# Two graphs per round in a four-layer graph network: wider products, fp32r parts, a reordered third layer

**Profile.** One profiled execution on the slowest core, in us unless ns is written; L12 is line 12 of the kernel. 1 busy time (PEld: TensorE's weight loads), 2 busy tenths in 40 slices (PEclk: granted clock), 3 DMA queues, 4 the chain that ended last, 5 costly groups with the idle time before them and its releaser, 6 DMA issues.

```text
span 2879.9 us, 74551 instructions
## 1 busy us (share of the span) xinstructions
PE 2744.9 (95%) x23682; PEld 2493.5 (87%) x23809; DVE 2285.2 (79%) x9428; ACT 2282.6 (79%) x7177; POOL 1786.2 (62%) x4512
## 2 busy tenths in 40 slices
PE   4999999999999999999999999999999999999985
PEld 3889889889889889888889889888888889888884
DVE  5688888888888888888888888888888888888874
ACT  4788888888888888888888888888888888888872
POOL 4566666666666666666666666666666666666652
PEclk9999999999999999999999999999999999999996
DMA  3000000000000000000000000000000000000000
GB/s 107 5 13 13 17 13 13 16 13 12 16 13 13 16 13 13 16 12 13 16 12 13 16 12 13 16 12 13 16 13 13 16 13 13 16 13 13 14 7 8
DMA packets 43398, 44.96 MB, mean 16 GB/s; under 512 B 4864, under 2 KB 42496, under 8 KB 42880
## 3 DMA queue, kind: packets, MB, share of 16 engines
q1 hardware_dynamic: 42864, 39.15, 4.3%
q10 hardware_dynamic: 144, 1.05, 0.1%
HBM read 23.40 MB, written 16.78 MB: 14 GB/s over the span
## 4 chain that ended last, share of the span: by engine, by line
PE 93%; DVE 3%; issue 2%; ACT 1%; POOL 1%; another core or an unknown queue 0%; DVEq 0%; POOLq 0%
PE pB L1031 14%; PE pA L950 12%; PE pB L1014 9%; PE pB L1068 8%; PE pE L950 6%; PE pF L935 5%; PE pC L1068 4%; PE pC L950 3%; PE pF L950 3%; PE pB L950 3%; PE pA L935 3%; PE pC L1058 3%; PE pF L1127 3%; PE pA L1108 2%; PE pE L1148 2%; PE pE L940 2%
## 5 line engine op out<-in xcount | busy, mean ns | idle before, releaser
L1031 PE MATMUL pB<-wout_high,B_h_high 128*128 128x258 f32 x1024 | 326.3, 319 | 3.0 <-DVE B_h_low L749 1.8
L615 ACT ACTIVATE F_s_t<-F_s_t,F_m 128x128 f32<-128x128 f32 x1024 | 327.6, 405 | 0.0
L1031 PE MATMUL pB<-wout_high,B_h_low 128*128 128x258 f32 x1024 | 290.0, 283 | 0.0
L1031 PE MATMUL pB<-wout_low,B_h_high 128*128 128x258 f32 x1024 | 289.4, 283 | 0.0
L1014 PE MATMUL pB<-attnT,whs 128*128 128x128 f32 x2048 | 286.1, 283 | 0.7 <-ACT attnT L543 0.7
L1014 PEld LDWEIGHTS pB<-attnT,whs 128*128 128x128 f32 x2048 | 251.1, 193 | 16.2 <-ACT attnT L543 1.1
L1031 PEld LDWEIGHTS pB<-wout_high,B_h_high 128*128 128x128 f32 x1024 | 193.8, 189 | 25.3 <-issue 21.2
L950 PE MATMUL pA<-wh_high,A_hT_high 128*128 128x512 f32 x512 | 212.1, 414 | 0.0
L607 ACT ACTIVATE D_q_t<-pB,bq_c 128x128 f32<-128x128 f32 x256 | 80.1, 364 | 161.8 <-PE pB L1068 161.8
L536 ACT ACTIVATE A_l<-A_l,A_m 128x128 f32<-128x128 f32 x512 | 198.2, 396 | 5.2 <-DVE A_m L763 5.1
L950 PE MATMUL pA<-wh_low,A_hT_high 128*128 128x512 f32 x512 | 201.2, 393 | 0.0
(11 more groups left out here) (244 smaller groups left out, 11337.9 us busy)
## 6 DMA issues: line engine op xcount, KB each, us to landing
xs<-in_x SPq DMA_DIRECT2D x128, 128.0 KB, 2.0
out_x<-xs SPq DMA_DIRECT2D x128, 128.0 KB, 1.7
a_b<-in_a_heads ACTq DMA_DIRECT2D x1, 1024.0 KB, 4.1
wh_w<-in_w_heads SPq DMA_DIRECT2D x2, 512.0 KB, 6.7
wout_w<-in_w_out SPq DMA_DIRECT2D x1, 1024.0 KB, 5.9
w_w<-in_w SPq DMA_DIRECT2D x2, 256.0 KB, 5.9
wij_w<-in_wijT SPq DMA_DIRECT2D x1, 512.0 KB, 5.9
aout_b<-in_a_out SPq DMA_DIRECT2D x1, 256.0 KB, 6.1
```

The lines of the kernel that those rows point to most:

```text
L615: last = act.activation(F_s[:, h, :], F_s[:, h, :], ACT.Exp, scale=-1.0, bias=F_m[:, h:h + 1])
L1031: last = pe.matmul(pB[:, 0, 0:D + 2], a, w[:, k, :], start=(k == 0 and i == 0), stop=(k == KH - 1 and i == 2))
```

**Timings so far.**

| | before |
|---|---|
| median of 3 runs | 2881.07 us |
| span of the profiled execution | 2879.9 us |
| TensorE matmul busy | 2744.9 us (95%) |
| TensorE weight load busy | 2493.5 us (87%) |
| VectorE busy | 2285.2 us (79%) |
| ScalarE busy | 2282.6 us (79%) |
| GpSimd busy | 1786.2 us (62%) |
| chain that ended last | TensorE 93%, VectorE 3%, issue 2% |

**Task.**

```python
# first: graph attention, 4 heads, then a second attention, a feed-forward part and a layernorm
Wh = einsum('bnf,hfo->bhno', x, W); f1 = Wh . a[:, :O]; f2 = Wh . a[:, O:]
e = leaky(f1[..., None] + f2[..., None, :], 0.01); e = where(adj > 0, e, -1e9)
h = elu(softmax(e) @ Wh);  out = elu(gat(h, W_out, a_out))
y = relu(out @ w1 + b1) @ w2 + b2 + out;  y = layernorm(y) * gamma + beta
# second: attention with 8 heads of 32, masked by adj
q = h @ Wq.T + bq; k = h @ Wk.T + bk; v = h @ Wv.T + bv
out = softmax(where(adj, q k^T / sqrt(32), -inf)) v @ Wo.T + bo
# third: sums over neighbours
out = deg * (x @ Wi.T + b) + adj @ (x @ Wj.T)
# fourth: graph attention with one head of 128, slope 0.2, concatenated with its h
```

**Modification.** A round handles two graphs (a pair, G = 2, W = 256 columns). Chains have no fixed stage any more: each step in an order list carries its own distance in rounds (`E_left.0:8` works on the pair eight rounds back). `xs` has 8 slots of two graphs (before: 8 slots of one). The stored parts of the change:

- q, k, the hidden layer and the first logits become fp32r parts with the weights stationary and 256 columns (both graphs) moving.
- High parts of `relu(layernorm(x))` are made straight from PSUM; the low parts of A and D move from GpSimd to VectorE, that of the hidden layer's input is new there.
- The first attention's logits come out transposed from the product; GpSimd builds two fp32r operands of them, and the bf16 three-part transpose is gone.
- Third layer: `x @ [Wj, Wi]` first, 512 columns for a graph, then the adjacency product on both graphs at once; before, the adjacency product came first and fed both.
- Weights before splitting share memory with work tiles. All order lists are new.

```diff
-            for i in range(GRAPHS + len(CHAINS) - 1):
+            plan = [(name, int(k)) for name, k in (step.split(":") for step in order)]
+            for i in range(PAIRS + max(k for name, k in plan)):
...
-            return xs[:, g % SLOTS, :]
+            return xs[:, (g // G) % PAIR_SLOTS, g % G, :]
...
+            for p in range(PAIRS - PAIR_SLOTS):
+                store(p)
+                sp.wait_ge(stored, 16 * (p + 1))
+                sp.wait_ge(x_loaded, 16 * (p + PAIR_SLOTS))
+                load(p + PAIR_SLOTS)
...
+            def split_transposed(dst, w_hl, hl):
+                for c in range(K):
+                    last = split_product(dst[:, c * W:(c + 1) * W],
+                                         [(*(w[:, k, c * P:(c + 1) * P] for w in w_hl),
+                                           *(t[:, k * W:(k + 1) * W] for t in hl)) for k in range(K)])
+                return last
...
-                project(pA[:, 0, 0:P], A_hT, wa_w).then_inc(S["A_f"], 1)
+                split_product(pA[:, 0, 0:W], [(*(w[:, k, :] for w in wa_hl), *(t[:, k * W:(k + 1) * W] for t in A_hT))
+                                              for k in range(K)]).then_inc(S["A_f"], 1)
...
-                pe.matmul(pA[:, 0, :], A_f1T[:, :], A_f2T[:, :, :].rearrange("r h m -> r (h m)"), start=True, stop=True)\
-                    .then_inc(S["A_s"], 1)
+                pe.matmul(pA[:, s, :], A_left[:, s * P:(s + 1) * P], A_right[:, s, :, :].rearrange("r h m -> r (h m)"),
+                          start=True, stop=True).then_inc(S["A_s"], 1)
...
-                transposed_product(pC[:, 0:D], w1_w, C_hT).then_inc(S["C_hid"], 1)
+                split_transposed(pC, w1_hl, C_hT_hl).then_inc(S["C_hid"], 1)
...
-                transposed_product(pB[:, 1, 0:D], wq_w, D_hT).then_inc(S["D_q"], 1)
+                split_transposed(pB[:, 1, :], wq_hl, D_hT).then_inc(S["D_q"], 1)
...
-                for c in range(K):
-                    for i, h in enumerate(E_hl):
-                        last = pe.matmul(pE[:, c * D:(c + 1) * D], h[:, c * P:(c + 1) * P], adj_deg[:, :],
-                                         start=(i == 0), stop=(i == 1))
-                last.then_inc(S["E_ah"], 1)
+                transposes(pE, E_z_t).then_inc(S["E_zT"], 1)
...
+                split_project(pE[:, :], E_hT, s, wij_hl).then_inc(S["E_m"], 1)
...
+                for i, t in enumerate(E_mj):
+                    last = pe.matmul(pE[:, :], adjT[:, :], t[:, :, :].rearrange("p g d -> p (g d)"),
+                                     start=(i == 0), stop=(i == 1))
+                last.then_inc(S["E_am"], 1)
...
+            def relu_low(chain, hl, scores):
+                def step(p):
+                    done(dve, chain + "_high", p)
+                    dve.scalar_tensor_tensor(out=hl[1][:, :], in0=scores, scalar=0.0, in1=hl[0][:, :].bitcast(F32),
+                                             op0=ALU.max, op1=ALU.subtract).then_inc(S[chain + "_low"], 1)
...
+                dve.scalar_tensor_tensor(out=slot(g), in0=pE[:, 0:D], scalar=deg[:, 0:1], in1=slot(g),
+                                         op0=ALU.mult, op1=ALU.add).then_inc(S["E_mi"], 1)
...
+                for h in range(H0):
+                    last = pool.tensor_scalar(A_right[:, :, h, :], f, right_keep[:, h:h + 1], right_ones[:, h:h + 1],
+                                              ALU.mult, ALU.add)
+                last.then_inc(S["A_fright"], 1)
```

More of the change, by code:

```diff
@@ L69, in gnn_stack @@
     P = 128
-    assert N == P and D == 2 * P
+    assert N == P and D == 2 * P and GRAPHS % 2 == 0
+    PAIRS = GRAPHS // 2
     K = D // P
+    G = 2
+    W = G * P
     H0 = w_heads.shape[0]
@@ L197, in gnn_stack @@
+        wq_w = E_z_t
+        wo_w = E_h3T[:, :].rearrange("p (k d) -> p k d", k=K)
+        wij_w = F_s_t[:, :, :].rearrange("p (k a) m -> p k (a m)", k=K)
+        products = D_v_t
         pA = ps("pA", [P, 2, 512])
@@ L221, in slot, with pair_slot, done, both @@
         def slot(g):
-            return xs[:, g % SLOTS, :]
[L224 to L244, removed]
+            return xs[:, (g // G) % PAIR_SLOTS, g % G, :]
+        def pair_slot(p):
+            return xs[:, p % PAIR_SLOTS, :, :]
+        def done(eng, name, n):
+            eng.wait_ge(S[name], n + 1)
+        def both(eng, name, p):
+            eng.wait_ge(S[name], G * p + G)
+        def before(eng, name, n):
+            if n > 0:
+                eng.wait_ge(S[name], n)
+        def beside(eng, name, n, last):
+            if 0 <= n < last:
+                eng.wait_ge(S[name], n + 1)
         def rounds(eng, order, steps, weights=None):
+            plan = [(name, int(k)) for name, k in (step.split(":") for step in order)]
             def one(i):
-                for name in order:
-                    g = i - CHAINS.index(name[0])
-                    if not isinstance(g, int) or 0 <= g < GRAPHS:
+                for name, k in plan:
+                    g = i - k
+                    if 0 <= g < PAIRS:
                         if weights and (name, g) in weights:
@@ L255, in one, with of_graph @@
                         steps[name](g)
-            for i in range(GRAPHS + len(CHAINS) - 1):
+            for i in range(PAIRS + max(k for name, k in plan)):
                 one(i)
+        def of_graph(make):
+            return [lambda p, s=s: make(G * p + s, p, s) for s in range(G)]
         def wide(row):
@@ L372, in other_low @@
[L372 removed]
+                                   ALU.subtract).then_inc(wout_lows, 1)
+            def other_low(some):
                 def make():
[L375 to L388 removed]
@@ L503, in relu_copy @@
-            def relu_copy(after, signal, dst, src):
-                def step(g):
-                    done(act, after, g)
-                    act.activation(dst, src, ACT.Relu).then_inc(S[signal], 1)
-                return step
-            def copy(after, signal, dst, src):
-                def step(g):
-                    done(act, after, g)
-                    act.activation(dst, src, ACT.Copy).then_inc(S[signal], 1)
-                return step
-            def A_whc_hi(g):
+                    for i in some:
+                        w, (high, low) = other_splits[i - 1]
+                        act.wait_ge(weights_loaded, LOADED)
+                        act.activation(flat(high), flat(w), ACT.Copy).then_inc(other_highs, 1)
@@ new lines, in other_high, with copy, step, A_fround @@
+                return make
+            def copy(after, signal, dst, src, func=ACT.Copy):
+                def step(p):
+                    done(act, after, p)
+                    act.activation(dst, src, func).then_inc(S[signal], 1)
+                return step
+            def A_fround(p):
+                done(act, "A_f", p)
+                before(act, "A_fright", p)
+                before(act, "A_fleft", p)
+                act.activation(A_f_t[:, :], pA[:, 0, 0:W], ACT.Copy).then_inc(S["A_fround"], 1)
@@ new lines, in A_exp, with A_attn @@
+            def A_exp(g, p, s):
+                done(act, "A_max", g)
+                for h in range(H0):
+                    last = act.activation(A_l[:, s, h, :], A_l[:, s, h, :], ACT.Exp, scale=-1.0, bias=A_m[:, s, h:h + 1],
+                                          accum_out=A_sum[:, s, h:h + 1])
+                last.then_inc(S["A_exp"], 1)
+            def A_attn(g, p, s):
+                done(act, "A_pT", g)
+                before(act, "B_ol", g - G + 1)
+                before(act, "B_oh", g - G + 1)
+                act.activation(attnT[:, s, :, :].rearrange("p h m -> p (h m)"), pA[:, s, :], ACT.Copy)\
+                    .then_inc(S["A_attn"], 1)
@@ new lines, in B_high, with step, B_whc @@
+            def B_high(part, cols):
+                def step(g, p, s):
+                    done(act, "B_h" + part, g)
+                    before(act, "B_wh", g)
+                    act.activation(B_hl_t[0][:, cols], B_e[:, cols], ACT.Copy).then_inc(S["B_high" + part], 1)
+                return of_graph(step)
+            def B_whc(g, p, s):
+                done(act, "B_wh", g)
+                before(act, "C_o", p)
+                act.activation(wh2[:, s, :], pB[:, 0, 0:D + 2], ACT.Copy).then_inc(S["B_whc"], 1)
@@ new lines, in E_mjhigh, with E_hc, pair @@
+            def E_mjhigh(g, p, s):
+                done(act, "E_m", g)
+                act.activation(E_mj[0][:, s, :], pE[:, D:2 * D], ACT.Copy).then_inc(S["E_mjhigh"], 1)
+            def E_hc(p):
+                done(act, "E_h", p)
+                before(act, "E_right", p)
+                act.activation(E_h_t[:, :, :].rearrange("p g d -> p (g d)"), pE[:, 0:G * (F3 + 2)], ACT.Copy)\
+                    .then_inc(S["E_hc"], 1)
+            def pair(name, steps):
+                return {f"{name}.{s}": step for s, step in enumerate(steps)}
@@ new lines, in w3_dots, with x_there, step @@
```

(142 more changed lines are left out.)

1276 lines of the change are left out of this document (614 added, 662 removed).

**Predicted.** TensorE was taken to bound the kernel, saving 1.2 to 1.4 us per graph: 40.5 us a pair, plus 0.5 us for the slot wait. 64 x 41.0 = 2624, plus 160 at the ends: 2785 us, range 2700 to 2865.

**After the run.** Change in run time: -4.0%.

The changed kernel takes 2767.65 us (median of 4 runs, 2762.69 to 2773.31) against 2882.26 us before: ratio 0.9603, 95% interval 0.9589 to 0.9618. It is 3.97% faster, some 115 us. The forecast was 2785 us within 2700 to 2865.

What follows compares the result with a forecast made beforehand.

Steps and rivals of the forecast that it cites:

- TensorE bounds the kernel: Mid-kernel TensorE, busy 490.2 of 500 us, stays the bound; 1.2 to 1.4 us less per graph, 40.5 us a pair.
- the hidden layer, q and k: On TensorE, these fp32 products, 2.7 us per graph, become fp32r parts of 0.71 us each: 0.5 us less.
- the third layer: On TensorE, 14 units of 256 columns instead of 16, but an extra transpose: 0.1 to 0.3 us.
- the first logits: On TensorE, two fp32 products (0.45) against six parts per pair (0.35), and their bf16 transpose (0.1) goes.
- "about 0.3 us" for fewer and shared steps: On TensorE, two logit transposes shared by two graphs and fewer fp32/fp32r changes: about 0.3 us per graph, estimated.
- fp32r in place of fp32: In the hidden layer, q and k on TensorE, fp32r parts of 256 columns save 0.5 us per graph.
- The wait for the slot: A new pair's statistics on VectorE wait for store and reload of the pair eight before: 0.5 us added per pair.
- VectorE stays near 17 us per graph: VectorE gains low parts and scaled sums, wider operations save about as much: near 17 us per graph, 85% of a round.
- The forecast's other side: Slot wait and single buffers make VectorE's in-order queue the bound: 43 us a pair, 2920 us; chance of slower 0.09.
- The ends: Filling and draining the pipeline, some 117 us before, grow by some 40 us with twice the work per step: 160 us.

**Why the prediction was right, and which terms were off.**

**The outcome.** The forecast was 2785 us, 2767.65 us was measured, ratio 0.9603. The main cause is less time on TensorE per graph. Without the wait described below, a round of two graphs takes 39.5 us and one of a single graph took 21.6, so a graph needs 19.75 us where it needed 21.6: 1.85 us less, 237 us over 128 graphs. Over half of that was given back: 38 us to longer ends (155 us against 117) and 95 us to a wait for memory slots, which a kernel with one slot more does not have (2673.09 us). The two leave 104 us of the 115 that were measured; the rest is within what rounds read from a trace and medians of different runs allow.

**TensorE bounds the kernel: right, the gain undersized.** The forecast took the time to be TensorE's, and the change to save it 1.2 to 1.4 us per graph; 1.85 us came. By the starts of the products, the hidden layer, q and k went from 2.6 to 2.2 us per graph (forecast 0.5 less, came 0.4), the third layer from 2.1 to 1.9 (0.1 to 0.3 forecast, 0.2 came), the first logits from 0.44 to 0.39 with their 0.12 us transpose gone. The term that the forecast had too small, "about 0.3 us" for fewer and shared steps, is the seam of the round, the short steps that hang on each other. Transposing the second logits, making them, and the second layer's scores took 1.58 us per graph, with a wait for VectorE in it. With pairs, they take 0.84 us per graph (1.02 us for one transpose, two logits and one score step, plus 0.66 for the other score step, halved). That is 0.74 us of the 1.85. The order is part of it: with nine slots, putting the logits back behind their transpose cost 40 us, and the same 0.31 us wait returned. Order alone was no way out for single graphs: two exchanges tried there made it 2.3% and 2.7% slower. That the whole of the 0.74 us is owed to the halved frequency and to the order is read from the traces, not shown by a run; 0.3 us of the 1.85 is spread over many steps and not assigned. The new form of the third layer was not run apart either. Seen another way, TensorE stood idle for 9.8 of 500 us before, 0.42 us per graph, and with nine slots for none of 500 us: some 0.4 us of the 1.85 are idle time gone, and the wait in the seam is most of it.

**fp32r in place of fp32: right.** The forecast gave the hidden layer, q and k 0.5 us per graph for it. With nine slots, fp32 products of 128 columns in those three layers cost 80 us more (2752.89 against 2673.09 us); they used the high parts alone, and the making of the low parts stayed. Their rounds were 1.16 us longer, 0.58 us per graph. That the pair is needed for it was not worked out in the forecast but is shown: the same fp32r parts in products of 128 columns start every 0.11 us, where 256 columns start every 0.12. Twelve such products, a layer of one graph, are 1.3 us, more than the 0.90 us of the fp32 form, and the kernel with them took 2912.87 us, longer than the kernel before.

**The wait for the slot: right mechanism, size off by more than a factor of three.** The forecast named the wait of a new pair's statistics for the store and the reload of its slot and gave it 0.5 us per pair, without a working. VectorE waited 130.3 us in all for the load, and the mean round was 41.20 us where 39.5 is undisturbed: 1.7 us per pair, and 95 us over the 56 pairs that take a reloaded slot. The runs agree: a ninth slot took 2767.65 to 2673.09 us, and moving the one waiting step later in VectorE's queue took it to 2683.60 us. So the slot wait alone cost 95 us, nearly as much as the whole change gained.

In the main the price comes from the slower transfers. A store took 2.1 to 4.5 us to land (median 2.1), a load 2.5 us and more (median 2.7). In 18 of 38 rounds the reloaded data was there 4.7 to 4.9 us after VectorE's last work on the old pair; VectorE waited some 1.5 us, and the round stayed at 39.6 to 39.9 us. In the other 20 it was there after 5.1 to 7.2 us. VectorE runs its queue in order, and a copy that TensorE needs stands three places behind, so TensorE then stood for 1.4 or 2.6 us, and the round took 41.1 to 43.9 us. Two things added to the delay: that copy itself grows when it is late, and behind some of the gaps TensorE's granted clock fell (both below).

**VectorE stays near 17 us per graph: right.** It is busy for 414 of 500 us in the middle, 17.1 us per graph at a round of 41.2 (17.6 before). The forecast's other side was that its queue becomes the bound at 43 us a pair. Eight of 38 rounds took 43.8 to 43.9 us, but the mean was 41.20. With the waiting step only four steps earlier in its queue, rounds averaged 46.6 us and the kernel took 3079.85 us, so the danger was real and the order had little room.

**The ends: right for their growth, and luck in the total.** The forecast took the ends, what a run takes beyond its rounds, from 117 us to some 160. From runs on half the graphs they are 117 us for the kernel before and 155 us for pairs with nine slots. Beside 64 mean rounds of 41.2 us the changed kernel has only 131 us left. Two things make up the difference to 155: its first eight pairs reload no slot and pay no wait (8 x 1.7 = 14 us), and the runs on half the graphs give a round of 39.34 us where the middle of the trace has 39.5 (10 us over 64). The forecast's total, 64 x 41.0 + 160, came near 64 x 41.2 + 131 because its errors offset each other: a gain 1.0 us too small per pair, a wait 1.2 us too small per pair, and ends 29 us too long. The mechanisms were right; that the total was within 18 us was partly luck.

**What to carry to other kernels.**

When a pipeline gets deeper, check the place in each in-order queue where a step waits for a recycled buffer: count the work that lies between the last use of the old content and the first use of the new, and compare it with the slowest store plus load, not the median. Here a round cost next to nothing where store and load took 4.9 us together, and 1.6 to 4.4 us where they took 5.1 to 7.2; one more slot, or moving one step by some eleven microseconds, was worth 3% of a kernel. Batch two items where it lets a stationary operand serve 256 columns in place of 128, since at 128 an fp32r product costs nearly the same; and price the seam of a loop, the short dependent steps between engines, separately from the products, since halving how often it comes can pay as much as cheaper products.

**What the runs showed of the hardware.**

**An fp32r product of 128 columns costs nearly as much as one of 256.** With other weights for each product, 128 columns start every 0.11 us, 256 every 0.12 us, 512 every 0.23 us. The Trainium skill, page TensorE: Matmul & The Clock Gate, section "Back-to-back issue gap", says that the spacing of such pairs is set by the weight load and the matmul together, with about 81 ns at 128 columns. Fp32r products do not keep that figure here: they start every 0.11 us at that width. What sets the 0.11 us, no run shows.

**A VectorE copy is up to three and a half times as long beside GpSimd.** The copy of 128x512 fp32 values inside SBUF took 426 to 429 ns in all 64 rounds with nine slots, and up to 1.53 us in the changed kernel. From that kernel's timeline (VectorE first, then GpSimd):

```profile
1519.62 0.43 DVE L984 COPY F_rb_t<-F_rec 128x512 f32<-128x512 f32 x1
```

```profile
1561.11 1.32 DVE L984 COPY F_rb_t<-F_rec 128x512 f32<-128x512 f32 x1
```

```profile
1559.65 1.27 POOL L465 TENSOR_TENSOR C_hid_low<-C_hid_t,C_hid_high 128x512 fp32r<-128x512 f32 x1 [6.53 <-ACT C_hid_high L541]
1560.88 1.27 POOL L482 TENSOR_TENSOR xs<-xs,bo_b 128x512 f32<-128x512 f32 x1
1562.10 1.46 POOL L472 TENSOR_TENSOR xs<-xs,beta_b 128x512 f32<-128x512 f32 x1
```

On time, the copy began at 1519.62, before GpSimd's operation of its round (1519.85). Late, it began at 1561.11 inside the operation of 1560.88 and ended at 1562.43, about 0.3 us after the next one's start at 1562.10. So it was between 400 and 2500 us throughout: each copy that began inside an operation of GpSimd took 0.49 to 1.53 us and ended 0.32 to 0.34 us after the start of the next one, and each that began before took 0.43 us. GpSimd's own operation at 1562.10 took 1.46 us, the two before it 1.27. A delay of VectorE thus prolonged itself. The Trainium skill, page GPSIMD Engine Reference, section "1. Specifications", says that GpSimd shares its SBUF interfaces with VectorE and that the two contend in VectorE's 2-port mode. The longer copies fit that, but no run shows whether this copy runs in that mode, and none varied GpSimd's work, so the sharing itself was not tried apart.

**A gap of 2.6 us lowered TensorE's clock in 10 of 17 cases.** Timeline of TensorE, then windows, both of the changed kernel:

```profile
1397.90 1.12 PE L1071 MATMUL pF<-ident,F_rb_t 128*128 128x128 f32 x4 [2.60 <-DVE F_rb_t L984]
1398.94 1.94 PE L1329 MATMUL pF<-F_pT,D_v_t 128*32 128x128 f32 x32
...
1562.48 0.66 PE L1071 MATMUL pF<-ident,F_rb_t 128*128 128x128 f32 x4 [2.61 <-DVE F_rb_t L984]
1563.07 1.08 PE L1329 MATMUL pF<-F_pT,D_v_t 128*32 128x128 f32 x32
```

```profile
1397.90:1401.30 3.40, 3.40 (x38) 2.55 (x39) 2.39 (x12) 1.65 (x8) 1.07 (x1) 0.53 0.00 0
1562.48:1565.88 3.40, 3.40 (x45) 2.77 (x46) 3.39 (x14) 1.76 (x9) 1.08 (x1) 1.00 0.00 0
1520.00:1523.40 3.40, 3.37 (x45) 2.67 (x45) 3.40 (x15) 2.47 (x11) 3.40 (x3) 1.00 0.00 0
```

Behind the first wait the granted clock was 0.53 of full, near the lower level of 1.2 GHz, and the same products (L1329) took 1.94 us where they took 1.08 behind the second. Between 300 and 2600 us TensorE waited 2.60 or 2.61 us for that copy 17 times. Behind 10 of these waits the granted clock was 0.51 to 0.57, behind the other 7 it was 1.00, and so it was behind all 12 waits of 1.38 or 1.39 us. What sets the 10 apart from the 7, no run shows. The price is in the rounds: 42.4 us where the clock stayed up behind the long wait, 43.8 to 43.9 us where it fell.

The Trainium skill, page TensorE: Matmul & The Clock Gate, section "HAM oscillation — how this bites in real kernels", tells of a kernel whose waits of some 3 to 5 us for transfers put TensorE back to its lower clock each time. This case agrees in part: waits of 2.6 us, one engine removed from the transfer, did so in 10 of 17 cases.

With the statistics moved earlier, TensorE stood idle for 199 us more than in the changed kernel (368.3 against 169.7 us), and its products, the same in number, were busy for 107 us more (2708.4 against 2601.7 us) at a mean granted clock of 0.933 against 0.978. That is how 172 us more of VectorE's waiting for loads became 305 us more of profiled span; how much of the 107 us the clock alone took was not measured apart.
